# One comparison of two tensors makes the one-hots of two units, in a graph kernel's adjacency build

## The chip, the cores and the metric

The kernel runs on one core of a Trainium2 chip. A core has five engines with queues of their own: TensorE (PE, with its weight loads shown as PEld), VectorE (DVE), ScalarE (ACT), GpSimd (POOL) and SyncE (SP). They meet through semaphores. The time is device microseconds of one execution, lower is better.

## What is computed

Two graph layers on 3125 nodes of 128 features and 53125 edges, sorted by destination. The first gathers and sums neighbours and edge features, the second is two normalised graph convolutions with edge weights:

```python
h = relu(layernorm(x))
h = h @ W_lin + b_lin
x = x + relu(segment_sum(h[dst] + (edge_attr @ W_edge + b_edge), src))
h = relu(layernorm(x))
# loops added with weight 1; deg = segment_sum(w, row); dinv = rsqrt(deg)
# twice, with a relu between:
h = segment_sum(dinv[row] * w * dinv[col] * (h @ W)[col], row) + b
x = x + h
```

## The kernel before

Nodes are padded to 25 tiles of 128. Both layers need sums over edges, and the kernel turns these into dense products: it builds, for one tile of 128 destination nodes after another, a count matrix and a weight matrix against all 3125 sources.

**Scatter.** Edges are read in chunks of 128. POOL (L520, in `scatter`) writes each chunk's records (64 features, a one, weight, source and destination within their tiles) to their places in a table in HBM, by an indirect DMA whose row numbers stand in the SBUF buffer `stage`. There are 416 of these scatters; 16 chunks are in flight. The edges are sorted, so the records of a tile are complete once the chunks up to it are scattered.

**Build.** SP loads a tile's records into `rec` (four tiles deep) in two pieces, units 0 to 5 and 6 to 25. A tile has 26 units (`TC`), one per source tile and one for overflow, of 128 records each. For unit u:

- DVE (`one_hots`) compares the records' destination and source with a row of numbers and writes two one-hot matrices, `ohd` and `ohs` (L1235, L1236). For every third unit (`WEIGHED`: 2, 5, 8, ... 23, eight of 26) it also writes the weighted source one-hot `ohw` (L1238). Slots are four deep, so u waits until unit u-4 is built. DVE's program runs three units ahead (`AHEAD = 3`).
- ACT (`weigh`, L630) writes `ohw` for the other 18 units. It does so for u+2 and then copies unit u's products out of PSUM (L676 and L678). ACT works in order.
- PE (`chunk`) multiplies: the count block (L910), the weight block (L915) and the edge features (L920). A unit's PSUM bank is one of two (`work`), so L910 of u waits for ACT's copies of u-2. Pieces of the previous tile's products stand between (L876).

DVE also adds ACT's copies of the edge features to a sum (`add_edges`, L1273, five a tile), the overflow unit's part (L1262, L1266) and the last row (L1280). After the build the two convolutions read the matrices back from HBM and multiply (L986).

The build loop is written out for four tiles, then repeated. The order on each engine is the order of the code:

```python
for j in range(TC):
    ...
    if j in EDGE_ADDS and not first:
        add_edges(t - 1, 1 - par, EDGE_ADDS.index(j))
    ...
        one_hots(q, u + AHEAD)
```

Of the kernel before, what the change touches and what calls it, by code (L numbers as in the profile page):

```python
# [8 lines left out]
ALU = mybir.AluOpType  # L9
ACT = mybir.ActivationFunctionType  # L10

P = 128
# [3 lines left out]
def build_graph_layers(nc, x, src, dst, edge_attr, edge_weight, W_lin, b_lin, W_edge, b_edge,  # L16
                       W1, b1, W2, b2, out):
    N, D = x.shape
    E, DE = edge_attr.shape
    T = -(-N // P)  # L20
# [14 lines left out]
    TC = T + 1  # L35
# [6 lines left out]
    NREC = 4  # L42
# [11 lines left out]
    with ExitStack() as ctx:  # L54
        def sb(name, shape, dt=F32):
            return ctx.enter_context(nc.sbuf_tensor(name, shape, dt))

        def sem(name):
            return ctx.enter_context(nc.semaphore(name))
# [22 lines left out]
        rec = sb("rec", [P, NREC, TC, REC])  # L82
# [3 lines left out]
        metaP = sb("metaP", [P, 3, C])  # L86
        edge_acc = sb("edge_acc", [P, T, DX])
        last_row = sb("last_row", [P, NR])
        ohd = sb("ohd", [P, 4, P])
        ohs = sb("ohs", [P, 4, P])  # L90
        ohw = sb("ohw", [P, 4, P])
        second = sb("second", [P, 2, 2 * P + DX])
        hslot = ohd
        iotaF = sb("iotaF", [P, P])
        iotaD = sb("iotaD", [P, P])
        pcol = sb("pcol", [P, 1])
        ident = sb("ident", [P, P])
        identB = sb("identB", [P, P], BF16)
# [115 lines left out]
        rec_rest = [sem(f"rec_rest{k}") for k in range(NREC)]  # L214
        ohd_ready = sem("ohd_ready")
        ohw_ready = sem("ohw_ready")
        built = sem("built")
        evac = sem("evac")
        rec_free = sem("rec_free")
# [42 lines left out]
        WEIGHED = range(2, TC, 3)  # L262
# [9 lines left out]
        def pieces_at(j):  # L272

            twos = PIECES - (TC - FROM)
            first = max(0, j - FROM) + min(max(0, j - FROM), twos)
            return list(range(first, first + (1 if j - FROM >= twos else 2))) if j >= FROM else []

        def nodes_of(j):

            return NR if j == 0 else P  # L280

        def upper_half(ap):

            return ap.bitcast(BF16).rearrange("p (n h) -> p n h", h=2)[:, :, 1]
# [284 lines left out]
        def _(act):  # L569
# [51 lines left out]
            with act.If(fast):  # L621
                act.sem_inc(rec_free, NREC)

                def weigh(q, u):

                    s, j = u % 4, u % TC
                    if j in WEIGHED:
                        return
                    act.wait_ge(ohd_ready, q * (NREC * TC) + u + 1)
                    act.activation(ohw[:, s, :], ohs[:, s, :], ACT.Copy,  # L630
                                   scale=rec[:, (u // TC) % NREC, j, DE + 1:DE + 2]).then_inc(ohw_ready, 1)

                AHEAD = 2

# [13 lines left out]
                def tile(q, m):  # L648
# [3 lines left out]
                    for j in range(TC):  # L652
                        u = m * TC + j
                        if not (isinstance(q, int) and q == T // NREC and j + AHEAD >= TC):
                            weigh(q, u + AHEAD)
                        if j == 0:
# [28 lines left out]
                for q in range(PIECE):  # L685
                    at = slice(q * NP // PIECE, (q + 1) * NP // PIECE)
                    act.wait_ge(rest_ready, q + 1)
                    act.activation(parts[1][:, at], rows_z[:, at], ACT.Copy).then_inc(second_part, 1)
                for u in range(AHEAD):
                    weigh(0, u)  # L690
# [73 lines left out]
        def _(pe):  # L764
# [100 lines left out]
            with pe.If(fast):  # L865
# [21 lines left out]
                def chunk(q, m, j):  # L887
                    u = m * TC + j
                    s, b = u % 4, work[j % 2]
                    first = isinstance(q, int) and q == 0 and m == 0  # L890
                    if j in WEIGHED:
                        pe.wait_ge(ohd_ready, q * (NREC * TC) + (u + 1))
                    else:
                        pe.wait_ge(ohw_ready, q * (NREC * BY_ACT) + (m * BY_ACT + j + 1 - sum(w < j for w in WEIGHED)))

                    pieces = [] if first else pieces_at(j)
                    if isinstance(q, int) and q == 0 and m == 1 and j == FROM:
                        pe.wait_ge(parts_ready, 1)
                    for n in pieces[:1]:
                        mm = sum_row(q * NREC + (m - 1), 1 - m % 2, n)  # L900
                        if n == PIECES - 1:
                            mm.then_inc(row_summed, 1)

                    if not isinstance(q, int) or q * NREC * TC + u >= 2:
                        pe.wait_ge(evac, q * (NREC * TC) + (u - 1))
                    if j == 4 and not first:
                        sum_row_last(q * NREC + (m - 1), 1 - m % 2)

                    n = nodes_of(j)
                    pe.matmul(b[:, 0:n], upper_half(ohd[:, s, :]), upper_half(ohs[:, s, P - n:P]), start=True, stop=True,  # L910
                              skip_group_check=True)

                    for piece in pieces[1:]:
                        sum_row(q * NREC + (m - 1), 1 - m % 2, piece)
                    pe.matmul(b[:, P:P + n], ohd[:, s, :], ohw[:, s, P - n:P], start=True, stop=(j < TC - 1),  # L915
                              skip_group_check=True)
                    if j == TC - 1:

                        pe.matmul(b[:, P:2 * P], identB[:, :], identB[:, :], start=False, stop=True, skip_group_check=True)
                    pe.matmul(b[:, 2 * P:2 * P + DX], ohs[:, s, :], rec[:, m, j, 0:DX], start=True, stop=True,  # L920
                              skip_group_check=True).then_inc(built, 1)

                def tile(q, m):
                    for j in range(TC):
                        chunk(q, m, j)
# [80 lines left out]
        def _(dve):  # L1006
# [116 lines left out]
            for lo, hi in PAIRS:  # L1123
# [8 lines left out]
                                          op0=ALU.is_ge, op1=ALU.add))  # L1132
            link(dve.tensor_reduce(far[:, :], dhiB[:, 0:MIDDLE * UNIT], mybir.AxisListType.X, ALU.max))
            link(dve.scalar_tensor_tensor(out=bad[:, 0:1], in0=far[:, :], scalar=float(ZMID), in1=bad[:, 0:1],
                                          op0=ALU.is_ge, op1=ALU.add))
# [7 lines left out]
            for t in range(T):  # L1143
# [6 lines left out]
                                     op0=ALU.mult, op1=ALU.mult).then_inc(ln_shift, 1)  # L1150
# [7 lines left out]
                                          in1=acc[0:T, 4 * BANK:4 * BANK + T], op0=ALU.mult, op1=ALU.add))  # L1158
# [16 lines left out]
                                          op0=ALU.mult, op1=ALU.add))  # L1175
# [32 lines left out]
            with dve.If(fast):  # L1208
# [17 lines left out]
                dve.sem_inc(last_added, 1)  # L1226

                def one_hots(q, u):
                    m, j, s = (u // TC) % NREC, u % TC, u % 4
                    r = rec[:, m, j, :]  # L1230
                    if j in (LOADS[0][0], LOADS[1][0]):
                        part = rec_rest[m] if j else rec_in[m]
                        dve.wait_ge(part, q * 16 + (16 + 16 * (u // (NREC * TC))))
                    dve.wait_ge(built, q * (NREC * TC) + (u + 1))
                    dve.tensor_scalar(ohd[:, s, :], iotaD[:, :], r[:, DE + 3:DE + 4], None, ALU.is_equal)  # L1235
                    ins = dve.tensor_scalar(ohs[:, s, :], iotaF[:, :], r[:, DE + 2:DE + 3], None, ALU.is_equal)  # L1236
                    if j in WEIGHED:
                        ins = dve.tensor_scalar(ohw[:, s, :], iotaF[:, :], r[:, DE + 2:DE + 3], r[:, DE + 1:DE + 2],  # L1238
                                                ALU.is_equal, ALU.mult)
                    ins.then_inc(ohd_ready, 1)  # L1240

                AHEAD = 3

                def tile(q, m):
                    t, par = q * NREC + m, m % 2
                    for j in range(TC):
                        u = m * TC + j
                        first = isinstance(q, int) and q == 0 and m == 0
                        if j == 9 and not first:
                            add_last(t - 1)  # L1250
                        if j == ADD and not first:
                            add_second(t - 1, 1 - par)
                        if j in EDGE_ADDS and not first:
                            add_edges(t - 1, 1 - par, EDGE_ADDS.index(j))
                        if not (isinstance(q, int) and q == T // NREC and j + AHEAD >= TC):
                            one_hots(q, u + AHEAD)
                def add_second(t, par):

                    dve.wait_ge(evac, t * TC + TC)
                    n = P if not isinstance(t, int) or t else NR  # L1260
                    at = rows[:, par, :, bass.ds(t * P - OFF, P)] if n == P else rows[:, par, :, 0:NR]
                    dve.tensor_tensor(at, at, second[:, par, 0:2 * P].rearrange("p (m n) -> p m n", m=2)[:, :, P - n:P],  # L1262
                                      ALU.add).then_inc(row_ready, 1)
                    at = edge_acc[:, bass.ds(t, 1), :].rearrange("p a f -> p (a f)")
                    dve.wait_ge(edge_added, t + 2)
                    dve.tensor_tensor(at, at, second[:, par, 2 * P:2 * P + DX], ALU.add).then_inc(second_added, 1)  # L1266
# [13 lines left out]
                    dve.tensor_tensor(sum0[:, OFF + 6 * BANK:NP], sum0[:, OFF + 6 * BANK:NP], last_row[:, :],  # L1280
                                      ALU.add).then_inc(last_added, 1)

                for u in range(AHEAD):
                    one_hots(0, u)
                build_tiles(dve, tile)
                add_second(T - 1, 0)
                for q in range(len(EDGE_ADDS)):
# [66 lines left out]
            for g in range(NB + 2):  # L1354
                if g < NB:
                    dve.wait_ge(proj_done, g + 1)
                    dve.scalar_tensor_tensor(out=of(x_sb, g), in0=proj(g), scalar=0.0, in1=of(x_sb, g),  # L1357
                                             op0=ALU.max, op1=ALU.add).then_inc(rows_done, 1)
# [55 lines left out]
```

## Time and profile before

| | |
|---|---|
| runs | 911.02 us median of 3 (907.25 to 915.6) |
| profiled execution | 910.87 us, span 908.9 us |
| PE, PEld busy | 823.0 us (91%), 618.6 us (68%) |
| DVE, ACT, POOL busy | 529.5, 474.9, 426.6 us |
| mean granted TensorE clock | 0.926 |

Busy time is the union of an engine's instructions. A share over the whole span mixes the edge sorting at the start, the build, and the convolutions from about 626 us, so it does not say which engine the build waits for. The rows below are from one execution; times in them are us from the span's start.

### The profile page before, as it was taken

What the parts mean: (1) busy time and instruction counts of PE and PEld (TensorE: products, weight loads), DVE (VectorE), ACT (ScalarE), POOL (GpSimd) and SP (SyncE); (2) the same over time, 40 slices, a digit from 0 to 9 for tenths busy, and PEclk for the clock granted to TensorE, in tenths of its full rate; (3) what the DMA queues carried; (4) which work ended last, traced back from release to release, by engine and by line L of the source; (5) the groups of instructions that cost most, each with busy time, mean ns of one, the idle gap of its engine ahead of it and who ended that gap; (6) DMA issues with size and microseconds to landing.
All of it is one profiled execution on the core that took longest, in us unless ns stands there. A gap on an engine that the chain in (4) does not pass through costs nothing.

```text
span 908.9 us, 19755 instructions
## 1 busy us (share of the span) xinstructions
PE 823.0 (91%) x5447; PEld 618.6 (68%) x5447; DVE 529.5 (58%) x2141; ACT 474.9 (52%) x1903; POOL 426.6 (47%) x431
## 2 busy tenths in 40 slices
PE   5676699999989999888898979998999999999997
PEld 3235488899878988778787868985555556555554
DVE  7988789999879978777777867855000004000002
ACT  1102799999979979777777867862010002000001
POOL 1777767777777777777777777300000000000000
PEclk9855699999989999998888988998999999999999
DMA  8699757476656676655556554465888886888872
GB/s 317 175 358 357 227 154 210 146 197 200 170 160 190 190 184 172 190 175 165 166 165 170 181 152 155 157 217 192 310 305 294 311 310 213 302 311 301 302 262 71
DMA packets 158781, 199.65 MB, mean 220 GB/s; under 512 B 118270, under 2 KB 125357, under 8 KB 152274
## 3 DMA queue, kind: packets, MB, share of 16 engines
q1 hardware_dynamic: 129032, 138.31, 48.2%
q10 hardware_dynamic: 16330, 45.80, 13.7%
q0 software_dynamic: 13312, 14.48, 5.3%
q14 instruction: 85, 0.70, 0.3%
q8 instruction: 22, 0.36, 0.2%
HBM read 118.83 MB, written 78.68 MB: 217 GB/s over the span
## 4 chain that ended last, share of the span: by engine, by line
PE 39%; POOL 24%; issue 15%; DMA 11%; DVE 8%; SPq 3%; POOLq 0%; ACT 0%; DVEq 0%; ACTq 0%
PE acc L986 29%; POOL records L520 24%; DMA records<-stage 6%; DMA stage<-metaX 5%; PE acc L915 1%; PE acc L876 1%; PE acc L792 1%; PE acc L858 1%; DVE arena L1124 1%; PE acc L793 1%; PE acc L920 1%; SPq L358 1%; DVE arena L1063 1%; DVE z_sb L1378 1%; DVE stats L1141 1%
## 5 line engine op out<-in xcount | busy, mean ns | idle before, releaser
L520 POOL DMA_INDIRECT records<-stage x416 | 422.3, 1015 | 149.7 <-issue 119.9
L915 PE MATMUL acc<-ohw,ohd 128*128 128x128 f32 (+1 forms) x1300 | 278.2, 297 | 0.0
L986 PE MATMUL acc<-arena,ohd 128*128 128x447 f32 (+1 forms) x700 | 265.4, 541 | 3.8 <-DVE x_sb L1357 3.8
L676 ACT ACTIVATE arena<-acc 128x256 f32<-128x256 f32 (+1 forms) x625 | 239.4, 383 | 54.2 <-PE acc L920 40.2
L1235 DVE TENSOR_SCALAR ohd<-iotaD,rec 128x128 f32<-128x128 f32 x650 | 203.0, 312 | 82.8 <-PE acc L920 45.0
L920 PE MATMUL acc<-rec,ohs 128*128 128x66 f32 x1300 | 229.6, 260 | 0.0
L986 PEld LDWEIGHTS acc<-arena,ohd 128*128 128x128 f32 x700 | 133.5, 191 | 134.6 <-issue 134.4
L915 PEld LDWEIGHTS acc<-ohw,ohd 128*128 128x128 f32 x1300 | 209.5, 201 | 0.0
L920 PEld LDWEIGHTS acc<-rec,ohs 128*128 128x128 f32 x1300 | 208.0, 202 | 0.3
L630 ACT ACTIVATE ohw<-ohs,rec 128x128 f32<-128x128 f32 x450 | 182.6, 406 | 27.3 <-DVE ohs L1236 27.1
L1236 DVE TENSOR_SCALAR ohs<-iotaF,rec 128x128 f32<-128x128 f32 x650 | 194.8, 300 | 0.3
L910 PE MATMUL acc<-ohs,ohd 128*128 128x128 bf16 (+1 forms) x650 | 148.4, 228 | 40.5 <-ACT edge_buf L678 31.9
L876 PE MATMUL acc<-arena,scratch 128*128 128x256 bf16 x600 | 159.6, 286 | 1.1 <-DVE arena L1262 1.1
L678 ACT ACTIVATE edge_buf<-acc 128x66 f32<-128x66 f32 x625 | 141.0, 226 | 0.0
L910 PEld LDWEIGHTS acc<-ohs,ohd 128*128 128x128 bf16 x650 | 65.7, 101 | 81.6 <-ACT edge_buf L678 37.6
L876 PE MATMUL acc<-arena,sumT 128*128 128x256 bf16 x300 | 85.0, 283 | 0.0
L876 PEld LDWEIGHTS acc<-arena,scratch 128*128 (+1 forms) x600 | 80.4, 134 | 2.3 <-DVE arena L1262 1.3
L1378 DVE SCALAR_TENSOR_TENSOR z_sb<-acc,dinv,x_sb 128x128 f32<-128x128 f32 x25 | 6.5, 340 | 127.8 <-PE acc L858 127.8
L1238 DVE TENSOR_SCALAR ohw<-iotaF,rec 128x128 f32<-128x128 f32 x200 | 70.7, 354 | 0.0
L747 ACT ACTIVATE ohd<-x_sb,coef 128x128 f32 (+1 forms) x25 | 12.1, 492 | 105.7 <-PE acc L986 104.6
L752 ACT ACTIVATE ohd<-z_sb,dinv 128x128 f32 (+1 forms) x25 | 9.8, 401 | 106.8 <-PE acc L986 104.4
L1273 DVE TENSOR_TENSOR edge_acc<-edge_acc,edge_buf 128x330 f32<-128x330 f32 x125 | 61.5, 495 | 0.0
(179 smaller groups left out, 448.3 us busy)
## 6 DMA issues: line engine op xcount, KB each, us to landing
arena<-wmat SPq DMA_DIRECT2D x50, 1562.5 KB, 7.1
wmat<-arena ACTq DMA_DIRECT2D x72, 390.5 KB
rec<-records SPq DMA_DIRECT2D x25, 680.0 KB, 4.8
records<-rec SPq DMA_DIRECT2D x19, 884.0 KB, 6.7
stage<-in_edge_attr_dram SPq DMA_DIRECT2D x103, 128.0 KB
wmat<-arena ACTq DMA_DIRECT2D x24, 391.0 KB
records<-stage POOLq DMA_INDIRECT x416
records<-rec ACTq DMA_DIRECT2D x6, 884.0 KB, 8.9
```

The source lines that it names most:

```text
L520: pool.indirect_dma_start(out=records[:, :], out_offset=bass.IndirectOffsetOnAxis(ap=stage[0:n, k, c, REC:ROW].bitcast(I32), axis=0), in_= ...
L630: act.activation(ohw[:, s, :], ohs[:, s, :], ACT.Copy, scale=rec[:, (u // TC) % NREC, j, DE + 1:DE + 2]).then_inc(ohw_ready, 1)
L676: act.activation(rows[:, par, :, at:at + n], work[j % 2][:, 0:2 * P].rearrange("p (m n) -> p m n", m=2)[:, :, 0:n], ACT.Copy)
L678: act.activation(edge_row[:, par, j, :], work[j % 2][:, 2 * P:2 * P + DX], ACT.Copy).then_inc(evac, 1)
L876: return pe.matmul(acc[:, lo:hi], parts[n % 3][:, bass.ds(t * P, P)], upper_half(rows[:, par, 0, lo:hi]), start=False, stop=False, skip_gr ...
L910: pe.matmul(b[:, 0:n], upper_half(ohd[:, s, :]), upper_half(ohs[:, s, P - n:P]), start=True, stop=True, skip_group_check=True)
L915: pe.matmul(b[:, P:P + n], ohd[:, s, :], ohw[:, s, P - n:P], start=True, stop=(j < TC - 1), skip_group_check=True)
L920: pe.matmul(b[:, 2 * P:2 * P + DX], ohs[:, s, :], rec[:, m, j, 0:DX], start=True, stop=True, skip_group_check=True).then_inc(built, 1)
L986: mm = pe.matmul(acc[:, to:to + n], hslot[:, k, :], wslot[:, k, at:at + n], start=first, stop=False, skip_group_check=True)
L1235: dve.tensor_scalar(ohd[:, s, :], iotaD[:, :], r[:, DE + 3:DE + 4], None, ALU.is_equal)
L1236: ins = dve.tensor_scalar(ohs[:, s, :], iotaF[:, :], r[:, DE + 2:DE + 3], None, ALU.is_equal)
L1238: ins = dve.tensor_scalar(ohw[:, s, :], iotaF[:, :], r[:, DE + 2:DE + 3], r[:, DE + 1:DE + 2], ALU.is_equal, ALU.mult)
```

## The change

DVE's one-hots of two neighbouring units, source and destination, come from one `tensor_tensor` of 4 x 128 elements per partition: a row of numbers (`iotaP`, both variants) against the records' index fields, both operands broadcast. The slots of `ohs` and `ohd` become one tensor, `ohp`. The weighted one-hot becomes a `scalar_tensor_tensor` whose weight is a broadcast tensor instead of a second scalar, with a semaphore of its own, `ohw_made`, on which PE waits for the weighed units. `ohd_ready` is raised by two per pair. The pair waits until unit u-3 is built, where unit u waited for u-4, and `AHEAD` becomes 2.

```diff
-        ohd = sb("ohd", [P, 4, P])
-        ohs = sb("ohs", [P, 4, P])
+        ohp = sb("ohp", [P, 4, 2, P])
+        ohs, ohd = ohp[:, :, 0, :], ohp[:, :, 1, :]
...
                     if j in WEIGHED:
-                        pe.wait_ge(ohd_ready, q * (NREC * TC) + (u + 1))
+                        pe.wait_ge(ohw_made, q * (NREC * len(WEIGHED)) + (m * len(WEIGHED) + WEIGHED.index(j) + 1))
...
-                    dve.wait_ge(built, q * (NREC * TC) + (u + 1))
-                    dve.tensor_scalar(ohd[:, s, :], iotaD[:, :], r[:, DE + 3:DE + 4], None, ALU.is_equal)
-                    ins = dve.tensor_scalar(ohs[:, s, :], iotaF[:, :], r[:, DE + 2:DE + 3], None, ALU.is_equal)
-                    if j in WEIGHED:
-                        ins = dve.tensor_scalar(ohw[:, s, :], iotaF[:, :], r[:, DE + 2:DE + 3], r[:, DE + 1:DE + 2],
-                                                ALU.is_equal, ALU.mult)
-                    ins.then_inc(ohd_ready, 1)
-
-                AHEAD = 3
+                    dve.wait_ge(built, q * (NREC * TC) + (u + 2))
+                    dve.tensor_tensor(ohp[:, s:s + 2, :, :], iotaP[:, :, :].unsqueeze(1).broadcast_to([P, 2, 2, P]),
+                                      rec[:, m, j:j + 2, DE + 2:DE + 4].unsqueeze(3).broadcast_to([P, 2, 2, P]),
+                                      ALU.is_equal).then_inc(ohd_ready, 2)
+                    for k in range(2):
+                        if j + k in WEIGHED:
+                            r = rec[:, m, j + k, :]
+                            dve.scalar_tensor_tensor(out=ohw[:, s + k, :], in0=iotaF[:, :], scalar=r[:, DE + 2:DE + 3],
+                                                     in1=r[:, DE + 1:DE + 2].broadcast_to([P, P]), op0=ALU.is_equal,
+                                                     op1=ALU.mult).then_inc(ohw_made, 1)
+
+                AHEAD = 2
...
-                        if not (isinstance(q, int) and q == T // NREC and j + AHEAD >= TC):
+                        if j % 2 == 0 and not (isinstance(q, int) and q == T // NREC and j + AHEAD >= TC):
                             one_hots(q, u + AHEAD)
```

Where the instructions stand changes on DVE. In the second tile, between its second and third edge additions (j = 8 and 12), DVE had these rows before; `built` is PE's count of units built:

```order
L1273 TENSOR_TENSOR edge_acc<-edge_acc,edge_buf 128x330
L1235 TENSOR_SCALAR ohd<-iotaD,rec 128x128 [waits built]
L1236 TENSOR_SCALAR ohs<-iotaF,rec 128x128
L1238 TENSOR_SCALAR ohw<-iotaF,rec 128x128
L1280 TENSOR_TENSOR z_sb<-z_sb,last_row 128x53 [waits last_taken]
```

After this stand three more units' pairs of rows, each with a wait of its own. Now the same stretch, up to the third addition, reads as follows (line numbers are a few later):

```order
L1278 TENSOR_TENSOR edge_acc<-edge_acc,edge_buf 128x330
L1236 TENSOR_TENSOR ohp<-iotaP,rec 128x512 [waits built]
L1242 SCALAR_TENSOR_TENSOR ohw<-iotaP,rec 128x128
L1285 TENSOR_TENSOR z_sb<-z_sb,last_row 128x53 [waits last_taken]
L1236 TENSOR_TENSOR ohp<-iotaP,rec 128x512 [waits built]
```

Four waits have become two, all instructions have two tensors as operands, and a unit's one-hots come with its neighbour's. On ACT and PE the order stays; what differs is a wait. PE, at a unit that DVE weighs and the one behind it, before:

```order
L876 MATMUL acc<-arena,scratch 128x256 [waits ohd_ready]
L910 MATMUL acc<-ohs,ohd 128x128 [waits evac]
L876 MATMUL acc<-arena,sumT 128x256
L915 MATMUL acc<-ohw,ohd 128x128
L920 MATMUL acc<-rec,ohs 128x66
L876 MATMUL acc<-arena,scratch 128x256 [waits ohw_ready]
```

and now:

```order
L877 MATMUL acc<-arena,scratch 128x256 [waits ohw_made]
L911 MATMUL acc<-ohp 128x128 [waits evac]
L877 MATMUL acc<-arena,sumT 128x256
L916 MATMUL acc<-ohw,ohp 128x128
L921 MATMUL acc<-rec,ohp 128x66
L877 MATMUL acc<-arena,scratch 128x256 [waits ohw_ready]
```

Only the semaphore of the weighed unit has changed; `evac` (ACT's copies) still stands ahead of each count block.

## Rows read from the trace of the kernel before

**Rows 1.** The page: each engine's busy time, and the chain that ended last.

```profile
PE 823.0 (91%) x5447; PEld 618.6 (68%) x5447; DVE 529.5 (58%) x2141; ACT 474.9 (52%) x1903; POOL 426.6 (47%) x431
...
PE 39%; POOL 24%; issue 15%; DMA 11%; DVE 8%; SPq 3%; POOLq 0%; ACT 0%; DVEq 0%; ACTq 0%
```

**Rows 2.** Build stretches: length; PE, PEld, DVE, ACT, POOL busy (count); clock; DMA, GB/s.

```profile
105.00:362.00 257.00, 249.10 (x2319) 224.98 (x2320) 228.13 (x942) 228.25 (x982) 195.90 (x194) 0.97 0.64 184
...
362.00:554.90 192.90, 168.99 (x1484) 154.30 (x1484) 143.05 (x593) 144.70 (x620) 147.48 (x150) 0.88 0.58 170
...
565.20:601.90 36.70, 36.13 (x337) 32.70 (x335) 30.45 (x128) 32.56 (x141) 9.26 (x9) 0.95 0.35 126
```

**Rows 3.** Timeline of ACT: last copies of two tiles (start us, us).

```profile
231.61 0.22 ACT L671 ACTIVATE second<-acc 128x66 f32<-128x66 f32 x1
...
249.21 0.22 ACT L671 ACTIVATE second<-acc 128x66 f32<-128x66 f32 x1
```

**Rows 4.** Waits from 105 to 362 us (first row), then 362 to 554.9.

```profile
DVE ohd L1235 <- PE acc L920: 19.0, 65, 2.2
...
DVE ohd L1235 <- DMA rec<-records: 22.3, 6, 6.6
...
POOL records L520 <- DMA stage<-metaX: 3.1, 10, 0.3
```

**Rows 5.** Timeline of all engines, two units near 221 us.

```profile
220.24 0.34 PE L920 MATMUL acc<-rec,ohs 128*128 128x66 f32 x2
...
220.90 0.22 ACT L678 ACTIVATE edge_buf<-acc 128x66 f32<-128x66 f32 x1
220.92 0.34 PE L920 MATMUL acc<-rec,ohs 128*128 128x66 f32 x2
...
221.00 0.40 ACT L630 ACTIVATE ohw<-ohs,rec 128x128 f32<-128x128 f32 x1
...
221.21 0.22 PE L910 MATMUL acc<-ohs,ohd 128*128 128x128 bf16 x1
...
221.29 0.30 DVE L1235 TENSOR_SCALAR ohd<-iotaD,rec 128x128 f32<-128x128 f32 x1 [0.20 <-PE acc L920]
221.29 0.38 ACT L676 ACTIVATE arena<-acc 128x256 f32<-128x256 f32 x1
...
221.69 0.35 DVE L1238 TENSOR_SCALAR ohw<-iotaF,rec 128x128 f32<-128x128 f32 x1
```

**Rows 6.** The same place: two scatters of POOL, an addition beside the second.

```profile
220.61 0.96 POOL L520 DMA_INDIRECT records<-stage  x1 [0.31 <-issue]
...
221.87 1.40 POOL L520 DMA_INDIRECT records<-stage  x1 [0.30 <-issue]
...
221.95 0.50 DVE L1273 TENSOR_TENSOR edge_acc<-edge_acc,edge_buf 128x330 f32<-128x330 f32 x1
```

**Rows 7.** Timelines of DVE and POOL ahead of the build.

```profile
62.33 12.06 DVE L1124 TENSOR_TENSOR arena<-dhiB,iotaB 128x625 bf16<-128x625 bf16 x17
...
64.25 1.13 POOL L520 DMA_INDIRECT records<-stage  x1 [0.30 <-issue]
65.68 1.13 POOL L520 DMA_INDIRECT records<-stage  x1 [0.30 <-issue]
...
75.59 0.96 POOL L520 DMA_INDIRECT records<-stage  x1 [0.30 <-issue]
```

**Rows 8.** DVE's groups by shape: count, busy us, mean ns, idle before.

```profile
L1128 DVE TENSOR_TENSOR listF<-listF 104x511 f32<-104x511 f32 x1 | 0.7, 693 | 0.0
...
L1112 DVE SCALAR_TENSOR_TENSOR scratch<-scratch 128x352 f32<-128x352 f32 x1 | 0.5, 526 | 0.0
```

**Rows 9.** PE's units after a tile's start, and that stretch (as rows 2).

```profile
479.14 0.53 PE L920 MATMUL acc<-rec,ohs 128*128 128x66 f32 x2
480.52 0.33 PE L920 MATMUL acc<-rec,ohs 128*128 128x66 f32 x2
...
477.00:480.50 3.50, 3.50 (x24) 3.37 (x23) 2.74 (x12) 2.41 (x10) 2.83 (x3) 0.51 0.61 174
```

## What the change is predicted to do

> **What bounds the kernel now.** I read the page first: VectorE (DVE) is busy 529.5 us of 908.9, and the chain that ended last runs 24% through GpSimd (POOL) [rows 1]. So the chain is where to look, not the busiest share. The reader should see that POOL's part of the chain is the indirect DMA of L520, the scatter of one chunk of 128 edge records, and that it lies in the build, from about 105 us to 602 us. The table of stretches splits the build [rows 2]. From 105 to 362 us PE is busy 249.1 of 257 us: PE and its neighbours set the pace, one tile per 17.60 us (two tile ends, 231.83 and 249.43 [rows 3]). From 362 to 554.9 us PE is busy only 169 of 192.9 us at a granted clock of 0.88, and the waits say why [rows 4]: DVE's first comparison of a tile waits for the DMA of its records, 22.3 us in six waits, while POOL waits 3.1 us for its data. Records come no faster than POOL scatters: 192.9 us over 150 scatters is 1.286 us each, 257/194 = 1.325 in the first stretch. Undisturbed, one takes 0.96 us and starts 0.30 us after the last one's end, 1.26 us [rows 7]. After 565 us all needed records are in and the last two tiles run 36.7 us [rows 2]; what follows the build is not touched.
>
> DVE itself is not late: its comparisons wait for PE, 19.0 us in 65 waits of the first stretch [rows 4].
>
> **The change, term by term.** DVE's own work. Now two units cost four tensor_scalar comparisons, each taking DVE 0.20 us (the third instruction starts 0.40 after the first, 221.29 and 221.69 [rows 5]), so 0.80 us, and eight weighted ones a tile at 0.26 (221.69 to 221.95 [rows 5, 6]): 13 x 0.80 + 8 x 0.26 = 12.5 us. The new comparison has 512 elements and two tensors. The nearest row is L1128, 511 elements of fp32 from two tensors, 0.693 us [rows 8]. Back to back, L1124 of 625 elements takes 12.06/17 = 0.71 us each [rows 7], so one of 512 occupies DVE for about 0.60. The weighted form: two-tensor rows of 511 and 352 elements take 693 and 526 ns [rows 8], 1.05 ns per element, so 128 take about 290, occupying 0.20. Together 13 x 0.60 + 8 x 0.20 = 9.4 us a tile. That is 3.1 us of DVE saved per tile, some 78 us over 25 tiles, and I price it at nothing, since DVE waits for PE [rows 4].
>
> The wait. A pair (u, u+1) may start only when unit u-3 is built, one unit later for u than now, and ohd_ready comes at the end of 0.69 us. Queued behind it: ScalarE (ACT), whose weigh of u stands ahead of the copies out of unit u-2. Let unit u-3 end at 0. DVE starts 0.03 later (221.26 to 221.29 [rows 5]) and ends at 0.72; ACT weighs at 0.75 (the same 0.03), and its next copy starts 0.29 behind (221.00 to 221.29), at 1.04. Unit u-2 ends at 0.68 and its copy would start at 0.71: 0.33 late. The slack is small. Unit v ends at 220.58, its second copy at 221.12, and the first matmul L910 that overwrites this bank starts at 221.21 [rows 5]: 0.09. So PE slips 0.24, with a semaphore's 0.03, 0.27 us. Nine of 13 pairs a tile have a first unit that ACT weighs (the four others begin with a weighed unit of DVE's; its product is ready at 0.03 + 0.60 + 0.29 = 0.92, and PE needs it at 1.35, so it is covered by 0.43). A slip leaves the next pair that much slack, as its trigger is a unit that did not slip. I count every second, five of nine: 5 x 0.27 = 1.4 us. Tile 19.0 us in place of 17.6; the bounds are no slip (17.6) and all nine (20.0).
>
> POOL. This is the largest term. L1273 adds two tensors in SBUF. A scatter that starts at 221.87, 0.08 us ahead of such an addition, takes 1.40 us where its neighbour takes 0.96 [rows 6]: it ends 0.82 after the addition's end (222.45), as if it had stood still. Before the build DVE runs 17 two-tensor comparisons back to back, 12.06 us, 0.71 apart, with operands that are broadcast as in the change [rows 7]. There a scatter takes 1.13 us and starts every 1.44 us (64.25, 65.68), twice DVE's step; at 75.59, with DVE's comparisons over, it takes 0.96. So a scatter that meets such an instruction is let in at its end, and being let in sets it in step: its next request comes 1.26 us later, inside the next comparison whenever the pair's period is between 1.26 and about 1.9 us. In the changed build a pair's period is 17.6/13 = 1.354 us at the least and 19.0/13 = 1.46 us by the slip above. I take one scatter per pair, 1.46 us, while PE runs at its higher clock level; the bounds are 1.354 and 20.0/13 = 1.54. A comparison of one tensor does little: the scatter at 220.61 has one beside it (221.29) and takes 0.96 [rows 5, 6].
>
> The rule of the Trainium skill that speaks on this ("SBUF — State Buffer", section "Who interferes with whom") says that an instruction with two SBUF inputs contends with a GpSimd operation that reads SBUF, that a tensor_scalar in a two-port mode locks the whole shared pair, and infers that a two-tensor operation leaves descriptor generation alone as that needs the write side. By the inference the change would free POOL (the second rival); [rows 6, 7] show the scatter held, so here it does not hold for the whole of an indirect DMA.
>
> **The sum.** First stretch: 194 scatters x (1.46 - 1.325) = +26 us. PE alone would be some 14 tiles x 1.4 = 20 us later there, inside that. Second stretch: nine tiles of 16.7 scatters, 21.4 us each. After such a wait a tile's first four or five units run slowly (granted clock 0.51, the 1.2 GHz level; two units end 1.18 us apart [rows 9], not 0.68), and the comparisons lie far apart; 21 units, 10.5 pairs, are left. So 10.5 x 1.46 + 6.2 x 1.286 = 23.3 us, +1.9, times 9: +17. The last two tiles: 2 x 1.4 = +3. Together +46 on the profiled execution's 910.87 us, which is the runs' median within 0.2: **957 us**. With 1.354 and no slip: 194 x 0.029 = 6, (14.2 + 8.0 - 21.4) x 9 = 7, together 924 us. With 1.54: 42 + 24 + 5, 982 us.
>
> **Rivals.** First, the scatters fall in step but ACT absorbs the later weigh, since on average it has waits of its own: 924 us. For it speaks that ACT is busy 228 of 257 us in the first stretch [rows 2], against it the 0.09 us of slack [rows 5].
>
> Second, the other sign: POOL is freed. If the broadcast comparisons did not hold it and the tensor_scalar ones cost it what its mean now exceeds 1.26, then 194 x 0.065 + 150 x 0.026 = 16.5 us would go: 894 us. It decides if scatters of the changed build take 0.96 throughout. Against it stands [rows 7], with the same kind of instruction. The Trainium skill's inference, cited above, would give this one.
>
> Third, no hold but the slip: in the second stretch POOL sets the pace anyway, and the 1.4 us per tile of the first goes into waits that exist there; only the last tiles' 3 us stay, 914 us.
>
> Fourth, PE's added gaps bring the lower clock of [rows 9] into the middle of tiles: above 985 us.
>
> **How the numbers follow.** Forecast 0.62, first rival 0.18, second 0.09, third 0.06, fourth 0.05. The range reaches from under the first rival to the all-nine bound, 918 to 985 us, and leaves 0.20 out. About 1% (9 us) is what a measurement here can tell from no change: faster 0.09; same 0.06 and some 0.07 of the first rival's share, 0.13; slower 0.78.
>
> **What would show it.** Right: scatters at full granted clock of mean 1.1 to 1.2 us, most starting one pair's period apart and ending some 0.83 us after a comparison's end; tile ends 18.5 to 19.5 us apart before the first record wait; PE's L911 waiting for ACT's copies every second pair; DVE busy far less, with no effect. The comparison at 0.69 us, the weighted one at 0.29. Wrong: scatters at 0.96 in the build (POOL term gone), or tiles at 17.6 (slip gone).

## The result and the profile after

The changed kernel takes 939.07 us (median of four runs, 937.2 to 940.34) where the kernel before takes 911.1: a ratio of 1.031 [1.028, 1.034], so 28 us slower. The forecast was 957 in a range of 918 to 985.

The profiled execution has a span of 938.6 us where it was 908.9, +29.7. Its page gives, for each engine, the busy time, share and count; then the chain that ended last; then three groups (count, busy us, mean ns, idle before).

```profile
PE 844.2 (90%) x5447; PEld 617.2 (66%) x5447; DVE 462.7 (49%) x1166; ACT 486.6 (52%) x1903; POOL 455.1 (48%) x431
...
PE 36%; POOL 29%; issue 16%; DMA 9%; DVE 8%; SPq 1%; ACT 1%; POOLq 0%; ACTq 0%; DVEq 0%
...
L521 POOL DMA_INDIRECT records<-stage x416 | 450.8, 1084 | 149.0 <-issue 121.3
L1236 DVE TENSOR_TENSOR ohp<-iotaP,rec 128x512 f32<-128x512 f32 x325 | 225.2, 695 | 178.6 <-PE acc L921 151.8
...
L1242 DVE SCALAR_TENSOR_TENSOR ohw<-iotaP,rec 128x128 f32<-128x128 f32 x200 | 69.1, 345 | 0.0
```

Against [rows 1], DVE is busy 67 us less, and nothing came of it. POOL is busy 28.5 us more, its share of the chain rose from 24 to 29%, and almost all of that is one line: the same 416 scatters take 450.8 us instead of 422.3, 1084 ns each instead of 1015. This one group accounts for nearly the whole loss in size; the rest of the profile must show whether POOL is indeed what the build waits for.

The table of stretches answers to [rows 2] (columns as there). The first stretch ends with tile 14, counted from 0, the second 9 us before the end of tile 22; the third is the last two tiles.

```profile
105.00:407.30 302.30, 286.87 (x2516) 246.82 (x2516) 205.06 (x429) 255.10 (x1066) 236.76 (x216) 0.97 0.60 171
407.30:583.00 175.70, 151.32 (x1297) 131.95 (x1296) 105.32 (x225) 129.33 (x540) 136.68 (x129) 0.91 0.56 160
...
591.90:632.00 40.10, 38.41 (x337) 33.28 (x336) 26.02 (x55) 33.45 (x142) 10.04 (x10) 0.96 0.32 115
```

Scatters come every 302.3/216 = 1.400 us in the first stretch (1.325 before) and every 175.7/129 = 1.362 us in the second (1.286). Tiles 14, 22 and 24, the last, ended at 388.2, 565.3 and 602.0 us before and end at 407.5, 592.1 and 632.1 now: +19.2 by tile 14, +7.5 between tiles 14 and 22, +3.4 for the last two, +30.1 in all. What follows the build is as long as before (306.9, now 306.5 us), so the loss lies wholly in the build.

Two ends of neighbouring tiles, ACT's last copies, answer to [rows 3]:

```profile
243.94 0.23 ACT L672 ACTIVATE second<-acc 128x66 f32<-128x66 f32 x1
...
263.43 0.23 ACT L672 ACTIVATE second<-acc 128x66 f32<-128x66 f32 x1
```

A tile takes 19.49 us, where it took 17.60. The waits answer to [rows 4]: the first two lines from 105 to 407.3 us, the others from 407.3 to 583 us (total us, times, longest).

```profile
DVE ohp L1236 <- PE acc L921: 95.4, 135, 2.8
...
PEld acc L911 <- ACT edge_buf L679: 24.7, 77, 2.1
...
DVE ohp L1236 <- DMA rec<-records: 20.8, 4, 7.6
...
POOL records L521 <- DMA stage<-metaX: 2.1, 7, 0.3
```

DVE now waits for PE 95.4 us in 302.3, where it was 19.0 in 257, some four times as much per us: that is where its saving went. PE's count block L911 waits for ACT's copies 77 times in 15.5 tiles, five times a tile. The line of the kernel before, from 105 to 362 us, has 16 such waits in 14.6 tiles:

```profile
PEld acc L910 <- ACT edge_buf L678: 9.4, 16, 4.2
```

In the second stretch the waits for records are still there while POOL hardly waits for its data: records come no faster than POOL scatters, as before.

One place shows both costs. The timeline of DVE, POOL, ACT and PE at the end of a tile (start us, us, [idle before <- releaser]), to be read beside [rows 5, 6]:

```profile
222.11 0.28 PE L921 MATMUL acc<-rec,ohp 128*128 128x66 f32 x1
...
222.50 0.69 DVE L1236 TENSOR_TENSOR ohp<-iotaP,rec 128x512 f32<-128x512 f32 x1 [1.01 <-PE acc L921]
222.62 1.40 POOL L521 DMA_INDIRECT records<-stage  x1 [0.30 <-issue]
...
223.04 0.23 PE L911 MATMUL acc<-ohp 128*128 128x128 bf16 x1
...
223.22 0.40 ACT L631 ACTIVATE ohw<-ohp,rec 128x128 f32<-128x128 f32 x1 [0.23 <-DVE ohp L1236]
...
223.53 0.37 ACT L677 ACTIVATE arena<-acc 128x256 f32<-128x256 f32 x1
...
223.79 0.22 ACT L679 ACTIVATE edge_buf<-acc 128x66 f32<-128x66 f32 x1
...
223.94 0.69 DVE L1236 TENSOR_TENSOR ohp<-iotaP,rec 128x512 f32<-128x512 f32 x1 [0.75 <-PE acc L921]
224.06 0.10 PEld L911 LDWEIGHTS acc<-ohp 128*128 128x128 bf16 x1 [0.37 <-ACT edge_buf L679]
...
224.32 1.14 POOL L521 DMA_INDIRECT records<-stage  x1 [0.30 <-issue]
```

The slip: the comparison ends at 223.19, ACT had waited 0.23 us for it, weighs at 223.22, and only then copies (223.53, 223.79 to 224.01). PE's next unit starts behind that, at 224.06, 1.02 us after the last one at 223.04, where a unit took 17.60/26 = 0.68 on average. The hold (a scatter that stands still while DVE's instruction runs): the scatter of 222.62 ends at 224.02, 0.83 us after the comparison's end at 223.19. The next one, requested at 224.32, falls into the next comparison (223.94 to 224.63) and ends at 225.46, again 0.83 after it.

Not every scatter is caught. Where a tile's pairs lie furthest apart (226.89 and 228.71), POOL gets ahead. POOL's and DVE's timeline there:

```profile
227.36 1.06 POOL L521 DMA_INDIRECT records<-stage  x1 [0.30 <-issue]
228.72 0.96 POOL L521 DMA_INDIRECT records<-stage  x1 [0.30 <-issue]
229.98 0.97 POOL L521 DMA_INDIRECT records<-stage  x1 [0.30 <-issue]
...
228.71 0.73 DVE L1236 TENSOR_TENSOR ohp<-iotaP,rec 128x512 f32<-128x512 f32 x1 [1.12 <-PE acc L921]
```

The scatter that begins 0.01 us after a comparison's start goes through in 0.96, this time the comparison is 0.04 longer than its mean, and the following ones go free at 1.26 until one is caught again. So 14 scatters pass per tile of 13 pairs (19.49/1.400 = 13.9).

### The profile page after: what moved, and what is told of

The parts are those of the page before. It is cut to its first block, busy times and chain, and to the rows that moved or that the text cites. A ratio compares the mean times of both kernels' runs of the same rounds, so it can differ in the third digit from the quotient of the medians.

```text
span 938.6 us, 18995 instructions
## 1 busy us (share of the span) xinstructions
PE 844.2 (90%) x5447; PEld 617.2 (66%) x5447; DVE 462.7 (49%) x1166; ACT 486.6 (52%) x1903; POOL 455.1 (48%) x431
## 4 chain that ended last, share of the span: by engine, by line
PE 36%; POOL 29%; issue 16%; DMA 9%; DVE 8%; SPq 1%; ACT 1%; POOLq 0%; ACTq 0%; DVEq 0%
POOL records L521 29%; PE acc L987 28%; DMA records<-stage 5%; DMA stage<-metaX 4%; PE acc L793 1%; PE acc L859 1%; DVE arena L1125 1%; PE acc L794 1%; DVE ohp L1236 1%; PE acc L877 1%; PE acc L916 1%; DVE arena L1064 1%; DVE z_sb L1382 1%; SPq L359 1%; PE acc L921 1%
## 5 line engine op out<-in xcount | busy, mean ns | idle before, releaser
L521 POOL DMA_INDIRECT records<-stage x416 | 450.8, 1084 | 149.0 <-issue 121.3
L1236 DVE TENSOR_TENSOR ohp<-iotaP,rec 128x512 f32<-128x512 f32 x325 | 225.2, 695 | 178.6 <-PE acc L921 151.8
L916 PE MATMUL acc<-ohw,ohp 128*128 128x128 f32 (+1 forms) x1300 | 275.5, 295 | 0.0
L987 PE MATMUL acc<-arena,ohp 128*128 128x447 f32 (+1 forms) x700 | 264.8, 540 | 4.1 <-DVE x_sb L1361 4.1
L921 PE MATMUL acc<-rec,ohp 128*128 128x66 f32 x1300 | 227.2, 257 | 0.0
L987 PEld LDWEIGHTS acc<-arena,ohp 128*128 128x128 f32 x700 | 133.1, 190 | 134.6 <-issue 134.4
L631 ACT ACTIVATE ohw<-ohp,rec 128x128 f32<-128x128 f32 x450 | 180.9, 402 | 71.3 <-DVE ohp L1236 65.3
L916 PEld LDWEIGHTS acc<-ohw,ohp 128*128 128x128 f32 x1300 | 207.3, 199 | 0.8
L921 PEld LDWEIGHTS acc<-rec,ohp 128*128 128x128 f32 x1300 | 205.2, 199 | 0.3
L911 PE MATMUL acc<-ohp 128*128 128x128 bf16 (+1 forms) x650 | 148.2, 228 | 46.1 <-ACT edge_buf L679 32.5
L911 PEld LDWEIGHTS acc<-ohp 128*128 128x128 bf16 x650 | 65.4, 101 | 97.6 <-ACT edge_buf L679 60.6
L1242 DVE SCALAR_TENSOR_TENSOR ohw<-iotaP,rec 128x128 f32<-128x128 f32 x200 | 69.1, 345 | 0.0
```

Of the source, the lines that this page charges most:

```text
L521: pool.indirect_dma_start(out=records[:, :], out_offset=bass.IndirectOffsetOnAxis(ap=stage[0:n, k, c, REC:ROW].bitcast(I32), axis=0), in_= ...
L631: act.activation(ohw[:, s, :], ohs[:, s, :], ACT.Copy, scale=rec[:, (u // TC) % NREC, j, DE + 1:DE + 2]).then_inc(ohw_ready, 1)
L987: mm = pe.matmul(acc[:, to:to + n], hslot[:, k, :], wslot[:, k, at:at + n], start=first, stop=False, skip_group_check=True)
L1236: dve.tensor_tensor(ohp[:, s:s + 2, :, :], iotaP[:, :, :].unsqueeze(1).broadcast_to([P, 2, 2, P]), rec[:, m, j:j + 2, DE + 2:DE + 4].unsqu ...
L1242: dve.scalar_tensor_tensor(out=ohw[:, s + k, :], in0=iotaF[:, :], scalar=r[:, DE + 2:DE + 3], in1=r[:, DE + 1:DE + 2].broadcast_to([P, P]) ...
```

## The experiments

Two theories of the loss were set against each other, and both against their sum. **Hold**: DVE's long comparisons, by the prediction because they read two tensors, hold POOL's scatters. **Slip**: a pair's common readiness comes late for ACT's weigh, its copies come late, and PE slips. The first four kernels take one away and leave the other.

**ring8** gives the changed kernel eight slots. The pair then waits for a unit four earlier and is ready long before ACT needs it: the slip is taken away, the hold stays.

```diff
-                    s, j = u % 4, u % TC
+                    s, j = u % 8, u % TC
...
-                    dve.wait_ge(built, q * (NREC * TC) + (u + 2))
+                    if u >= 4 or not isinstance(q, int) or q:
+                        dve.wait_ge(built, q * (NREC * TC) + (u - 2))
...
-                AHEAD = 2
+                AHEAD = 4
```

> The changed kernel with eight slots for the one-hots in place of four, so that a pair may start four units earlier; all instructions are as in the change. Theory (the loss is a slip of PE behind the later pair, and a hold of GpSimd's scatters by comparisons of two tensors): the slips go, tiles of the first stretch come back to 17.6 us; the holds stay and, with pairs now evenly 1.354 us apart, scatters start every 1.35 us or so: 918 to 930 us, likeliest 924. Rival A (the slip is all, the hold costs nothing): 907 to 915 us, as before. Rival B (the hold is all, the slip is hidden): 935 to 942 us, as changed.

Measured: 919.56 us, ratio to the kernel before 1.011 [1.009, 1.013]. Its tile ends, its two stretches (columns as above) and a piece of POOL's and DVE's timeline:

```profile
231.19 0.22 ACT L683 ACTIVATE second<-acc 128x66 f32<-128x66 f32 x1
...
248.77 0.22 ACT L683 ACTIVATE second<-acc 128x66 f32<-128x66 f32 x1
...
105.00:362.00 257.00, 248.70 (x2323) 224.59 (x2323) 184.76 (x397) 228.08 (x984) 198.44 (x193) 0.97 0.62 179
390.20:572.60 182.40, 153.89 (x1361) 140.10 (x1360) 106.56 (x234) 132.79 (x570) 141.25 (x136) 0.89 0.56 163
...
222.10 1.05 POOL L532 DMA_INDIRECT records<-stage  x1 [0.30 <-issue]
223.46 1.05 POOL L532 DMA_INDIRECT records<-stage  x1 [0.30 <-issue]
...
222.99 0.69 DVE L1248 TENSOR_TENSOR ohp<-iotaP,rec 128x512 f32<-128x512 f32 x1 [0.26 <-PE acc L932]
```

Tiles are back at 17.58 us. The scatters still stand in step: the one of 223.46 ends at 224.51, 0.83 after the comparison of 222.99, and they follow each other at the pairs' 1.36. In the second stretch one takes 182.4/136 = 1.341 us. The hold alone costs 1.1%.

**ts_pair** keeps the changed kernel's pairs and waits, but does the work in comparisons of one tensor and 128 elements, the weighted ones too: slip with next to no hold.

```diff
-                    dve.tensor_tensor(ohp[:, s:s + 2, :, :], ...)
+                    dve.tensor_scalar(ohs[:, s, :], iotaF, r0[:, DE + 2:DE + 3], None, ALU.is_equal)
+                    dve.tensor_scalar(ohd[:, s, :], iotaD, r0[:, DE + 3:DE + 4], None, ALU.is_equal)
+                    dve.tensor_scalar(ohs[:, s + 1, :], iotaF, r1[:, DE + 2:DE + 3], None, ALU.is_equal).then_inc(ohd_ready, 1)
+                    dve.tensor_scalar(ohd[:, s + 1, :], iotaD, r1[:, DE + 3:DE + 4], None, ALU.is_equal).then_inc(ohd_ready, 1)
...
```

> The changed kernel's waits and pairs, but with four comparisons of one tensor per pair, and the weighted one with two scalars again; the first unit is announced behind the third comparison (0.69 us after the start, as with the single one). Theory: the slip stays, tiles of the first stretch at 19.3 to 19.8 us; the hold is gone, scatters of median 0.96 and a pace of 1.30 us; the later tiles catch up part of the slip, as records come early again: 915 to 925 us. Rival A (slip alone): 935 to 942. Rival B (hold alone): 907 to 915.

Measured: 914.76 us, ratio 1.007 [1.004, 1.009]. Tile ends, stretches, and POOL near 223 us:

```profile
244.08 0.23 ACT L672 ACTIVATE second<-acc 128x66 f32<-128x66 f32 x1
...
263.44 0.23 ACT L672 ACTIVATE second<-acc 128x66 f32<-128x66 f32 x1
...
105.00:362.00 257.00, 243.59 (x2132) 210.53 (x2133) 202.68 (x864) 216.98 (x903) 196.33 (x200) 0.97 0.62 178
387.00:566.00 179.00, 170.01 (x1526) 146.22 (x1525) 143.56 (x610) 152.46 (x638) 137.21 (x138) 0.99 0.59 175
...
222.16 0.96 POOL L521 DMA_INDIRECT records<-stage  x1 [0.30 <-issue]
223.42 0.96 POOL L521 DMA_INDIRECT records<-stage  x1 [0.31 <-issue]
```

Tiles take 19.36 us; scatters take 0.96 us at the median and come every 257/200 = 1.285 us. The short comparisons hold a scatter by 0.10 us at most (1.06 us). The build now never waits for records (the granted clock is 0.99 in the second stretch, where it was 0.88): PE, slower throughout, has become what sets the time, and most of its slip went into waits that POOL had imposed before.

**even_w** takes the slip away in another place. It leaves the changed kernel's comparisons and waits and lets DVE weigh the first unit of every pair, so that ACT's weigh of a first unit is gone.

```diff
-        WEIGHED = range(2, TC, 3)
+        WEIGHED = range(0, TC, 2)
```

> The changed kernel with the units that DVE weighs moved: all first units of pairs (13 a tile) in place of every third unit (8). Theory (the slip comes from ACT, whose weigh of a pair's first unit stands ahead of its copies): ACT now weighs second units only, a unit's time later, so the slip goes, tiles of the first stretch 17.3 to 17.8 us; the hold stays: 917 to 927 us. Rival (PE slips because the pair itself starts late): tiles stay at 19 us and more, 932 to 942 us.

Measured: 920.7 us, ratio 1.010 [1.008, 1.012]. Tile ends and stretches:

```profile
231.04 0.22 ACT L672 ACTIVATE second<-acc 128x66 f32<-128x66 f32 x1
...
248.59 0.22 ACT L672 ACTIVATE second<-acc 128x66 f32<-128x66 f32 x1
...
105.00:362.00 257.00, 244.40 (x2320) 225.32 (x2321) 204.67 (x467) 217.86 (x913) 198.53 (x190) 0.98 0.64 183
393.00:577.00 184.00, 154.31 (x1360) 143.22 (x1360) 118.52 (x272) 125.25 (x527) 142.54 (x137) 0.87 0.57 162
```

Tiles take 17.55 us, although the comparison starts as late as in the changed kernel. So the late readiness hurts through ACT's order, weigh ahead of copies, and not through PE's own need of the one-hots. Scatters go one per pair, 257/190 = 1.353.

**unit_tt** puts one piece into the kernel before: the two comparisons of one unit become a single one of 256 elements and two tensors; waits and weights stay.

```diff
-                    dve.tensor_scalar(ohd[:, s, :], iotaD[:, :], r[:, DE + 3:DE + 4], None, ALU.is_equal)
-                    ins = dve.tensor_scalar(ohs[:, s, :], iotaF[:, :], r[:, DE + 2:DE + 3], None, ALU.is_equal)
+                    ins = dve.tensor_tensor(ohp[:, s, :, :], iotaP[:, :, :],
+                                            r[:, DE + 2:DE + 4].unsqueeze(2).broadcast_to([P, 2, P]), ALU.is_equal)
```

> The kernel before, with the two comparisons of one unit fused into one of two tensors (256 elements, about 0.42 us); waits, slots and the weighted form are those of before. Theory: no slip, tiles at 17.6 us; scatters fall in step with every second comparison as they do ahead of the build, one per 1.354 us: 918 to 928 us. If the hold costs by the chance of meeting a comparison alone, the shorter ones cost less: 912 to 918. Rival A (no cost of the hold): 907 to 913.

Measured: 919.24 us, ratio 1.012 [1.010, 1.014], with these stretches:

```profile
105.00:362.00 257.00, 248.07 (x2305) 223.95 (x2305) 204.06 (x575) 226.09 (x976) 199.07 (x191) 0.96 0.62 179
371.30:573.00 201.70, 173.13 (x1530) 158.22 (x1530) 133.67 (x378) 148.55 (x639) 155.45 (x152) 0.88 0.57 165
```

One comparison of 0.42 us in place of two of 0.29 and 0.28 costs this without any pair: scatters 1.346 and 1.327 us apart, against 1.325 and 1.286 [rows 2].

**one_input** asks whether the length of the instruction or its second tensor holds POOL, and what the slip is worth in ns. It does the changed kernel's 512 elements from one tensor; the second unit's own indices and all destinations are left out.

```diff
-                    dve.tensor_tensor(ohp[:, s:s + 2, :, :], iotaP[:, :, :].unsqueeze(1).broadcast_to([P, 2, 2, P]),
-                                      rec[:, m, j:j + 2, DE + 2:DE + 4].unsqueeze(3).broadcast_to([P, 2, 2, P]),
-                                      ALU.is_equal).then_inc(ohd_ready, 2)
+                    dve.tensor_scalar(ohp[:, s:s + 2, :, :], iotaP[:, :, :].unsqueeze(1).broadcast_to([P, 2, 2, P]),
+                                      rec[:, m, j, DE + 2:DE + 3], None, ALU.is_equal).then_inc(ohd_ready, 2)
```

> The changed kernel, but its comparison of 512 elements takes the second operand as one scalar per record (a tensor_scalar on the same broadcast row of numbers), and the weighted form is the old one: the number of instructions, waits and pairs is as in the change, with one tensor read. It leaves out the second unit's own indices and the destinations, so the sums are not the reference's. Theory (the scatter is held by the second tensor in SBUF): scatters of median 0.96 us and a pace of about 1.30 us, a slip that depends on the instruction's length only: 908 to 918 us. Rival (any long DVE instruction holds the scatters): a pace of 1.37 to 1.41 us, 930 to 940 us.

Measured: 911.49 us, ratio 0.999 [0.998, 1.001]. Lines of DVE and of POOL:

```profile
222.83 0.49 DVE L1236 TENSOR_SCALAR ohp<-iotaP,rec 128x512 f32<-128x512 f32 x1 [0.21 <-PE acc L921]
224.44 0.49 DVE L1236 TENSOR_SCALAR ohp<-iotaP,rec 128x512 f32<-128x512 f32 x1 [1.12 <-PE acc L921]
...
228.78 0.65 DVE L1236 TENSOR_SCALAR ohp<-iotaP,rec 128x512 f32<-128x512 f32 x1 [0.64 <-issue]
...
223.09 1.06 POOL L521 DMA_INDIRECT records<-stage  x1 [0.30 <-issue]
224.45 0.96 POOL L521 DMA_INDIRECT records<-stage  x1 [0.30 <-issue]
...
228.24 0.96 POOL L521 DMA_INDIRECT records<-stage  x1 [0.30 <-issue]
```

The time lies in the theory's range, but the trace contradicts the theory. The scatter of 223.09 begins 0.26 us after a comparison of one tensor and ends at 224.15, 0.83 after that comparison's end (223.32): the mark of the hold. Between 105 and 600 us, 100 of the 102 scatters that begin 0.08 to 0.33 us after the start of such a comparison end so, and they take up to 1.22 us; the 20 that begin within 0.08 us, like the one of 224.45, take 0.95 to 0.97. The edge additions, of two tensors and 0.50 us, hold no longer: a scatter that begins 0.20 us into either takes 1.11 to 1.13. So it is the time that DVE's instruction still runs that holds a scatter, and not a second tensor. The rival had this right, and its time failed because the same number of elements takes 0.487 us at the median here, not 0.693: the holds are shorter and fewer. The pace is 1.33 and 1.31, slower than ts_pair's 1.285 and 1.297.

What does depend on the form is the other direction. The comparison of 228.78 begins 0.54 us after a scatter and takes 0.65 us. Of those that begin 0.45 to 0.75 us after one, 72 of 74 are longer than the median by 0.02 us or more, at most 0.73; of the changed kernel's comparisons of two tensors all 25 that begin there stay at 0.68 to 0.69.

A tile takes 18.52 us. That measures the slip: the comparison ends 0.206 us sooner, and five slips would give 19.49 - 5 x 0.206 = 18.46.

**w_ts** gives the changed kernel the old weighted form.

```diff
-                            dve.scalar_tensor_tensor(out=ohw[:, s + k, :], in0=iotaF[:, :], scalar=r[:, DE + 2:DE + 3],
-                                                     in1=r[:, DE + 1:DE + 2].broadcast_to([P, P]), op0=ALU.is_equal,
-                                                     op1=ALU.mult).then_inc(ohw_made, 1)
+                            dve.tensor_scalar(ohw[:, s + k, :], iotaF, r[:, DE + 2:DE + 3], r[:, DE + 1:DE + 2],
+                                              ALU.is_equal, ALU.mult).then_inc(ohw_made, 1)
```

> The changed kernel with the weighted one-hot in its old form (one tensor, two scalars). Theory: the eight short holds of a tile lie behind a long one and cost little, since a scatter is let in between the two: 934 to 940 us. Rival (they carry a share by their length): 928 to 934.

Measured: 938.05 us, ratio 1.031 [1.029, 1.033], the changed kernel's own. This part of the change does nothing measurable.

**edge10** turns the finding on the kernel before, whose edge additions hold scatters too [rows 6]: the same additions in ten shorter pieces.

```diff
-        EDGE_ADDS = (4, 8, 12, 16, 20)
+        EDGE_ADDS = (4, 6, 8, 10, 12, 14, 16, 18, 20, 22)
```

> The kernel before with its edge additions in ten pieces a tile in place of five (two tensors each, about 0.32 in place of 0.50 us). Theory (a scatter that meets an addition is held to its end, so the expected hold goes with the square of the length): half of the additions' hold goes, scatters 0.01 to 0.03 us faster each: 902 to 908 us. Rival (the hold is set by the number of such instructions, or is no bound of the time): 908 to 914 us.

Measured: 908.76 us, ratio 0.997 [0.995, 0.999]: 0.3% faster than the kernel before, which is in the rival's range and not in the theory's. The scatters' mean hardly moved (1010 ns, 1015 before) in the profiled execution, at 914.8 us the longest of this kernel; what gained the 0.3% stays open.

Side by side, with the pace of scatters in the two stretches:

| kernel | tile, us | us per scatter, first and second | last scatter starts at | ratio to before |
|---|---|---|---|---|
| before | 17.60 | 1.325, 1.286 | 576.0 | 1 |
| slip alone (ts_pair) | 19.36 | 1.285, 1.297 | 570.1 | 1.007 |
| hold alone (ring8) | 17.58 | 1.332, 1.341 | 585.3 | 1.011 |
| hold alone (even_w) | 17.55 | 1.353, 1.343 | 590.3 | 1.010 |
| both (the change) | 19.49 | 1.400, 1.362 | 603.7 | 1.031 |

Together they cost 3.1%, more than 0.7 and 1.1. The table shows how: the slip does not delay POOL by itself (570.1), but beside the hold it makes the pairs' period longer, 19.49/13 = 1.50 instead of 1.354, and scatters that stand in step with the pairs are stretched with it. A slower PE, which cost little while POOL ran ahead of it, slows POOL. By tile 14 the slip alone is as late as both, 406.5 us against 407.5; it gains most of this back by tile 22, 566.7 against 592.1 (565.3 before), because its records never come late.

## Why the prediction was right, and where it was off

**DVE's saving is worth nothing.** It held: 67 us of busy time went, into waits for PE. The comparison took 0.695 us for 0.69. The weighted form took 345 ns where 290 was forecast. The row to take was that of the old form, which has the same two operand values per record and took 0.35 [rows 5], not the longer shapes of [rows 8]; w_ts shows that this had no effect.

**The slip.** The mechanism and the count were right: five a tile, on ACT's order, and even_w takes it away there alone. Its size was 1.89/5 = 0.38 us, not 0.27, since the copies started 0.45 us after unit u-2 was ready in the place shown above (223.05 to 223.53, with 0.03 for a semaphore), where 0.33 was worked out. Of these 0.12 us DVE's start is 0.08: the comparison of 222.50 starts 0.11 us after unit u-3 ends (222.39), as 39 of 40 such starts between 180 and 262 us do, and 0.03 had been taken from the kernel before. The tile came out at 19.49 for a forecast 19.0, inside the bounds of 17.6 and 20.0.

**The hold.** That long comparisons hold scatters was right, and the mark that was named for it is there: held scatters end 0.83 us after a comparison's end (62 of the 103 scatters between 105 and 250 us were held, all of them with that mark). The step that failed is the size of this term, one scatter per pair at 1.46 us. I had every scatter in step with a pair's period between 1.26 and about 1.9 us. The periods do lie there, from 1.27 to 1.82 us between 222 and 264 us, but the upper bound was too high: a held scatter is followed by one that begins 0.83 + 0.30 = 1.13 us after the comparison's end, and behind the period of 1.82 that is 0.01 us after the next comparison's start, where it goes free (228.72 above). So do some behind it, and 14 scatters fall to a tile of 13 pairs. With the measured slip, one per pair would even have been 1.50; it was 1.400. In the second stretch it was 1.362, +0.076 a scatter, where +17 us had meant 17/150 = 0.113.

What the prediction gave as the reason of the hold, the second tensor, failed. one_input's comparisons of one tensor hold scatters to the same mark, so the change holds POOL because it makes one instruction of 0.69 us out of four of 0.28 to 0.29. The row taken for "a comparison of one tensor does little" could not show it, though comparisons of 128 elements do hold little, as they are short: there the comparison (221.29) begins 0.68 us after the scatter (220.61). In the changed kernel, scatters behind whose start a comparison of two tensors begins 0.2 to 0.9 us later, with nothing of DVE's running at the start, take 0.95 to 0.96 us as well, all 52.

**The sum.** Put into the prediction's own form, the measured paces give 194 x (1.400 - 1.325) = 14.6, 150 x (1.362 - 1.286) = 11.4 and 3.4 for the last two tiles: 29.4 us, against 29.7 in the span. So the form held, and the two POOL terms had been set at 26 and 17. The last term, +3, came out at 3.4. In the first stretch POOL's term is not what makes the tiles late, as the slip alone does that (ts_pair); it counts because the later records come late, and the last scatter starts 603.7 - 576.0 = 27.7 us later than before.

**The rivals.** Each of the first and the third was a real part of the case, and its price can be compared with the kernel that has it alone: hold without slip was put at 924, and ring8 and even_w ran 919.56 and 920.7; slip without hold at 914, and ts_pair ran 914.76. That the third comes so close is in part luck: it had POOL set the pace of the second stretch, where in ts_pair PE does. The second, that POOL is freed, did not occur. The inference of the Trainium skill behind it ("SBUF — State Buffer", section "Who interferes with whom"), that a two-tensor operation leaves descriptor generation alone, does not agree with this trace where a scatter begins while the comparison runs: there it takes up to 1.48 us instead of 0.96. The fourth, a lower clock, is out: 0.97 in the first stretch before and after.

## What to carry to other kernels

Fewer and longer instructions on an engine that waits anyway buy nothing, and their length can cost another engine: look first for what in the trace stretches an indirect DMA when it begins beside such an instruction, and sort those cases by the instruction's end before you blame its operands. If two units are made ready together, follow the first one's readiness to the next engine in order, and see what stands behind it there. Two small delays can multiply where one sets the step in which the other makes work wait, so price them together, and expect uneven gaps to let some of the work through.

## What the runs showed of the hardware

- An indirect DMA of POOL that begins while DVE runs a comparison or an addition of fp32 ends 0.83 us after that instruction's end, where this is later than its own 0.96; it must begin some 0.04 us after the instruction's start with two tensors, some 0.08 with one. With 512 elements and two tensors (0.69 us), all 191 that began 0.04 to 0.53 us after the instruction's start did so, and took up to 1.48 us; with 512 elements and one tensor (0.487 us) 100 of the 102 that began 0.08 to 0.33 us after it did, up to 1.22 us; with 128 and one (0.28 to 0.29 us) the longest took 1.08.
- If the two begin together, DVE is the one to be stretched: all 16 scatters that began 0.007 to 0.024 us after a two-tensor comparison's start took 0.95 to 0.96 us, and the comparison 0.73 to 0.75 instead of 0.69. A comparison of one tensor is stretched also if it begins 0.45 to 0.75 us after the scatter (72 of 74 in one_input, up to 0.73 us for 0.487), one of two tensors is not (none of 25). By what the two exclude each other is not seen in these records.
- 512 elements of fp32 compared with one value per partition took 0.487 us, with a second tensor 0.693; at 128 elements the weighted form takes the same either way (341 ns for two scalars in w_ts, 345 with a tensor).
